# Second layer's key and query weights multiplied with the feature projection on the chip, inside the first layer's routing

## What was changed

The product of a projection weight and the feature projection is a weight itself. The kernel after computes Wk P and Wq P, each 1024x1024, and the two joined biases during the first layer's routing: `joined(n)` is half of 128 of the 1024 rows, four f32 matmuls of 128x128 into one of the two banks of `PA`; ScalarE copies it to a ring of four buffers in the arena, and SyncE stores it to DRAM (`pw_d`) in rows of 512 bytes. The weights come as they are, in eight 512 KB loads for the keys, queued when the last aggregation matmuls are done, and eight for the queries, each after the copy of the key block that held its place. Six groups stand ahead of the gates, one in each rank step but two, the last eight and the biases behind the ranks. In the second layer the keys are projected by rows with the joined weight straight to features (bias and relu on VectorE), and the products of keys and values stand inside the key projection and, for the last quarter, after the first bank of the query projection. The queries are projected by columns straight to features. Both feature-product stages are gone, and the two factors 1/8 go into `kvbd` as 1/64.

```diff
@@ -60,6 +60,8 @@
 BOTH = 32
 EARLY = 4
 YRING = 8
+JRING = 4
+JOINED = 2 * 2 * KD
 
 
 B1 = 0
...
@@ -265,7 +269,14 @@
         def kv_acc(pr):
             return PA if pr % 2 == 0 else PS[:, 0:2, :]
         kvbd = PT[:, :, P:2 * P]
-        pbd = PT[:, :, 0:P]
+        pbd = F[:, B1 + KD * D:B1 + KD * D + D].rearrange("p (k c) -> p k c", c=P)
+        pb_row = F[0:1, B1 + (KD + 1) * D:B1 + (KD + 2) * D]
+
+        def natural(j):
+            return F[:, B1 + j % KD * D:B1 + (j % KD + 1) * D]
+
+        def joined_stage(j):
+            return F[:, KVO + j % JRING * D:KVO + (j % JRING + 1) * D]
         gcn_b = F[:, PTO:PTO + D]
         degs = F[:, PTO:PTO + T]
         deg_dst, deg_src, deg_tile = (F[:, PTO + a * GROUPS:PTO + (a + 1) * GROUPS] for a in range(3))
...
@@ -556,7 +571,37 @@
                         if bias:
                             bias_end.append(v.n)
 
-            def linear_cols():
+            def joined(n):
+
+                j, half = divmod(n, 2)
+                pr = j % KD
+                if n == 0:
+                    pe.wait_ge(p1_in, 16)
+                if half == 0:
+                    pe.wait_ge(nat_in[pr], 16 * (j // KD + 1))
+                if n >= 2:
+                    pe.wait_ge(jw_copied, n - 1)
+                for k in range(4):
+                    mm = pe.matmul(PA[:, half, k * P:(k + 1) * P],
+                                   natural(j)[:, (4 * half + k) * P:(4 * half + k + 1) * P], pbd[:, pr, :],
+                                   start=True, stop=True)
+                mm.then_inc(jw_full, 1)
+
+            def joined_biases():
+
+                pe.wait_ge(small_in, 32)
+                for half in range(2):
+                    pe.wait_ge(jw_copied, JOINED - 1 + half)
+                    for q in range(4):
+                        mm = pe.matmul(PA[0:1, half, q * P:(q + 1) * P], bcol[:, 0, 4 * half + q:4 * half + q + 1],
+                                       pbd[:, 4 * half + q, :], start=True, stop=True)
+                    mm.then_inc(jw_full, 1)
+                pe.wait_ge(jw_copied, JOINED + 1)
+                for pr in range(KD):
+                    mm = pe.matmul(PA[:, 0, 2 * pr:2 * pr + 2], pbd[:, pr, :], bcol[:, :, pr], start=True, stop=True)
+                mm.then_inc(jw_full, 1)
+
+            def linear_cols(between):
 
                 for q in range(NQ):
                     u = unit("split")
...
@@ -883,6 +929,7 @@
 
             pe.wait_ge(dmax_ready, 1)
             either(neighbours_rows)
+            mark["agg0"] = v.n
             turn_scores(0, NB - 3)
             route_pair(0, NB - 2)
             turn_pair(0, NB - 1)
@@ -891,6 +938,9 @@
             turn_scores(0, NB - 1)
 
 
+            pe.wait_ge(sm_in, 1)
+            for n in range(6):
+                joined(n)
             pe.wait_ge(gates_ready, 1)
             gts = rbf[0:R, 1024:1024 + 3 * NT * E].rearrange("p (a i e) -> p a i e", a=3, e=E)
             for a in range(3):
@@ -914,53 +964,58 @@
                         mm = pe.matmul(choice_gates(n)[0:R, c0:c0 + cn], gatesT[:, 2 + k, i * R:(i + 1) * R],
                                        gatesT[:, part, c0:c0 + cn], start=(part == 0), stop=(part == 1))
                 mm.then_inc(rank_full, 1)
+                if n % 10 != 9:
+                    joined(6 + n - n // 10)
             pe.wait_ge(rank_used, rank_ops[2 * NT - 1])
+            for n in range(24, JOINED):
+                joined(n)
+            joined_biases()
             row_tokens(0)
+            pe.wait_ge(jw_copied, JOINED + 3)
             experts(0)
 
 
             linear_rows("v1", lead=lambda b: lead_norm(b, 2 * NT, rows(B1)))
-            pe.wait_ge(small_in, 32)
-            linear_cols()
-            pe.wait_ge(v_free, v.n)
-            pe.wait_ge(p1_in, 16)
-            mark["kp1"] = v.n
-            for n in range(2 * NT + 2):
-                if n < 2 * NT:
-                    i, half = divmod(n, 2)
-                    bank = v.take(pe)
-                    for q in range(4):
-                        pr = 4 * half + q
-                        mm = pe.matmul(bank[0:R, q * P:(q + 1) * P], cols(B3)[:, pr, i * R:(i + 1) * R],
-                                       pbd[:, pr, :], start=True, stop=True)
-                    mm.then_inc(v_full, 1)
-                if n >= 2:
-                    m = n - 2
-                    i, half = divmod(m, 2)
-                    pe.wait_ge(v_free, mark["kp1"] + m + 1)
-                    for q in range(4):
-                        pr = 4 * half + q
-                        mm = pe.matmul(PA[:, half, q * P:(q + 1) * P], RB[0:R, m % 4, q * P:(q + 1) * P],
-                                       rows(B1)[:, i, pr * P:(pr + 1) * P], start=(i == 0 and q == 0),
-                                       stop=(i == NT - 1), skip_group_check=True)
+
+
+            def key_products(pairs, b):
+
+                for i in (2 * b, 2 * b + 1):
+                    for pr in pairs:
+                        mm = pe.matmul(PA[:, pr // 4, pr % 4 * P:(pr % 4 + 1) * P],
+                                       rows(B3)[:, i, pr * P:(pr + 1) * P], rows(B1)[:, i, pr * P:(pr + 1) * P],
+                                       start=(i == 0 and pr % 4 == 0), stop=(i == NT - 1), skip_group_check=True)
+                return mm
+
+            def quarter_before(n):
+
+                q, b = divmod(n, NB)
+                if q:
+                    if n == NB:
+                        pe.wait_ge(v_free, mark["k1"])
+                    pe.wait_ge(kr_done, (q - 1) * NB + b + 1)
+                    key_products((2 * q - 2, 2 * q - 1), b)
+
+            linear_rows("k1", between=quarter_before)
+
+            def last_quarter(n):
+
+                if n == 0:
+                    pe.wait_ge(kr_done, NQ * NB)
+                    for b in range(NB):
+                        mm = key_products((KD - 2, KD - 1), b)
                     mm.then_inc(kp_used, 1)
-            linear_cols()
-            pe.wait_ge(v_free, v.n)
+
+            mark["q1"] = v.n
+            linear_cols(last_quarter)
             pe.wait_ge(kvbd_ready, NH)
-            mark["qp1"] = v.n
-            for n in range(3 * KD + 2):
-                if n < 3 * KD:
-                    pr, c = divmod(n, 3)
-                    c0, cn = CH[c]
-                    pe.matmul(v.take(pe)[:, 0:cn], pbd[:, pr, :], cols(B3)[:, pr, c0:c0 + cn],
-                              start=True, stop=True).then_inc(v_full, 1)
-                if n >= 2:
-                    m = n - 2
-                    pr, c = divmod(m, 3)
-                    pe.wait_ge(v_free, mark["qp1"] + m + 1)
-                    pe.matmul(s.take(pe)[:, 0:CH[c][1]], kvbd[:, pr, :], RB[:, m % 4, 0:CH[c][1]],
-                              start=True, stop=True).then_inc(s_full, 1)
-            mark["qp1_s"] = s.n
+            for n in range(3 * KD):
+                pr, c = divmod(n, 3)
+                c0, cn = CH[c]
+                if c == 0 and pr % 2 == 0:
+                    pe.wait_ge(v_free, mark["q1"] + (pr // 2 + 1) * (T // AC))
+                pe.matmul(s.take(pe)[:, 0:cn], kvbd[:, pr, :], cols(B3)[:, pr, c0:c0 + cn],
+                          start=True, stop=True).then_inc(s_full, 1)
             linear_rows("wo1")
             mark["xl_wo1"] = count["piece"]
 
@@ -1033,6 +1088,24 @@
                     sp.wait_ge(xn_ready, (1 + 2 * layer) * NT + i + 1)
                     spread(sp, xn_d[i * R:(i + 1) * R, :], xn_tile(layer, i), xn_rt[b])
                     spread(sp, acc[layer][i * R:(i + 1) * R, :], rows((B3, B1)[layer])[:, i, :], acc_init[layer])
+                if layer == 0 and b == NB - 2:
+                    sp.wait_ge(v_full, mark["agg0"])
+                    for pr in range(KD):
+                        sp.dma_start(natural(pr), A["L1_mix_Wk"][pr * P:(pr + 1) * P, :]).then_inc(nat_in[pr], 16)
+                if layer == 0 and b == NB - 1:
+                    sp.dma_start(pbd, A["L1_mix_P"]).then_inc(p1_in, 16)
+
+            def store_joined():
+
+                for j in range(2 * KD):
+                    sp.wait_ge(jw_copied, 2 * (j + 1))
+                    pr = j % KD
+                    sp.dma_start(pw_d[j // KD][:, pr * P:(pr + 1) * P].rearrange("(k p) c -> p k c", p=P),
+                                 joined_stage(j).rearrange("p (k c) -> p k c", c=P)).then_inc(jw_st[j % JRING], 16)
+                    if j < KD:
+                        sp.dma_start(natural(j), A["L1_mix_Wq"][j * P:(j + 1) * P, :]).then_inc(nat_in[j], 16)
+                sp.wait_ge(jw_copied, JOINED + 2)
+                sp.dma_start(pb_d, pb_row).then_inc(pb_st, 16)
 
             def counts(then=None):
                 for c in range(T // AC):
@@ -1112,6 +1185,7 @@
             square(up_w[0], 0)
             store_normed(0, NB - 2)
             store_normed(0, NB - 1)
+            store_joined()
             for e in range(E):
                 if e:
                     square(up_w[e], 0)
```

(100 more changed lines are left out.)

## What the kernel has to compute

```python
# layer 1, mix
def _feature_map(t, P):
    proj = jnp.einsum('bhsd,hmd->bhsm', t, P)
    return jax.nn.relu(proj) * (1.0 / math.sqrt(P.shape[1]))
b, s, dim = x.shape
h, m, hd = P.shape

def split_heads(y):
    return y.reshape(b, s, h, hd).transpose(0, 2, 1, 3)
q = split_heads(x @ Wq.T + bq)
k = split_heads(x @ Wk.T + bk)
v = split_heads(x @ Wv.T + bv)
q_prime = _feature_map(q, P)
k_prime = _feature_map(k, P)
kv = jnp.einsum('bhsm,bhsd->bhmd', k_prime, v)
attn = jnp.einsum('bhsm,bhmd->bhsd', q_prime, kv)
attn = attn.transpose(0, 2, 1, 3).reshape(b, s, dim)
return attn @ Wo.T + bo
...
# layer 0, ffn: the routing
probs = jax.nn.softmax(x @ router_gate, axis=-1)
topw, topi = jax.lax.top_k(probs, K)
topw = topw / (topw.sum(-1, keepdims=True) + 1e-09)
gates = jnp.zeros((T, E), x.dtype).at[jnp.arange(T)[:, None], topi].set(topw)
top_g, tok_idx = jax.lax.top_k(gates.T, cap)
xe = x[tok_idx]
```

## Baseline

| | |
|---|---|
| time, median of 3 | 3207.25 us (3206.21 to 3208.53) |
| profiled execution | 3205.25 us, span 3203.5 us |
| mean granted TensorE clock | 0.97 of full |
| TensorE busy | 2997.8 us (94%) |
| VectorE busy | 2019.6 us (63%) |
| ScalarE busy | 1266.0 us (40%) |
| GpSimd busy | 454.2 us (14%) |
| chain that ended last | TensorE 85%, VectorE 8%, issue 2%, ScalarE 2%, DMA 1% |
| DMA over the span | 344.39 MB, mean 108 GB/s |

### Its profile

How to read it: one execution, slowest core, us unless ns; L and a number is a source line. 1 busy time by engine, 2 the same in 40 slices (tenths; PEclk the granted TensorE clock), 3 DMA queues, 4 the chain that set the end, 5 groups by cost and what they waited for, 6 DMA issues and landing times.

```text
span 3203.5 us, 52951 instructions
## 1 busy us (share of the span) xinstructions
PE 2997.8 (94%) x22168; PEld 2749.1 (86%) x22168; DVE 2019.6 (63%) x3533; ACT 1266.0 (40%) x2173; POOL 454.2 (14%) x328
## 2 busy tenths in 40 slices
PE   6999999999999699999699999999999999979997
PEld 6998898379986598898599998899999999968887
DVE  7986477977886744444466665676355653656665
ACT  4463055444421034433354434444134521425554
POOL 1034443443000111211100000000000000002222
PEclk9999999999999799999899999999999999989999
DMA  8322112123044256654721000363322333248997
GB/s 276 104 59 44 1 17 58 1 55 82 1 115 138 48 159 180 180 155 134 194 90 36 31 29 29 105 158 89 95 82 67 101 80 105 92 134 233 263 266 211
DMA packets 261917, 344.39 MB, mean 108 GB/s; under 512 B 40706, under 2 KB 223016, under 8 KB 259988
## 3 DMA queue, kind: packets, MB, share of 16 engines
q1 hardware_dynamic: 169511, 211.56, 22.0%
q0 software_dynamic: 43312, 77.14, 12.2%
q10 hardware_dynamic: 48829, 51.86, 5.5%
HBM read 264.10 MB, written 76.40 MB: 106 GB/s over the span
## 4 chain that ended last, share of the span: by engine, by line
PE 85%; DVE 8%; issue 2%; ACT 2%; DMA 1%; SPq 0%; ACTq 0%; POOL 0%; DVEq 0%; POOLq 0%
PE PV L489 18%; PE PV L491 17%; PE PV L490 17%; PE PV L602 5%; PE PS L489 3%; PE PS L491 3%; PE PS L490 3%; PE PV L872 3%; PE PA L639 1%; PE PV L778 1%; PE PA L793 1%; PE PS L793 1%; PE PV L818 1%; DVE b L2037 1%; PE PA L833 1%
## 5 line engine op out<-in xcount | busy, mean ns | idle before, releaser
L489 PE MATMUL PV<-WH,b_split 128*125 128x256 f32 (+2 forms) x3708 | 1078.7, 291 | 53.7 <-DVE b_split L1737 34.0
L490 PE MATMUL PV<-WH,b_split 128*125 128x256 f32 (+2 forms) x3708 | 1065.7, 287 | 0.0
L491 PE MATMUL PV<-WH,b_split 128*125 128x256 f32 (+2 forms) x3708 | 1065.3, 287 | 0.3 <-issue 0.3
L1737 DVE TENSOR_TENSOR b_split<-b,b_split 128x500 fp32r<-128x500 f32 x1040 | 687.4, 676 | 397.6 <-ACT b_split L1332 379.6
L1332 ACT CAST b_split<-b 128x500 fp32r<-128x500 f32 x1040 | 626.5, 612 | 747.9 <-PE PV L491 723.9
L489 PEld LDWEIGHTS PV<-WH,b_split 128*125 128x125 f32 (+2 forms) x3708 | 690.8, 186 | 76.5 <-issue 31.1
L490 PEld LDWEIGHTS PV<-WH,b_split 128*125 128x125 f32 (+2 forms) x3708 | 693.5, 187 | 9.9
L491 PEld LDWEIGHTS PV<-WH,b_split 128*125 128x125 f32 (+2 forms) x3708 | 690.7, 186 | 12.0 <-issue 0.7
L1726 DVE TENSOR_TENSOR WH<-WS,WH 128x1024 fp32r<-128x1024 f32 x292 | 344.3, 1220 | 116.2 <-ACT WH L1322 115.0
L1322 ACT CAST WH<-WS 128x1024 fp32r<-128x1024 f32 x292 | 291.6, 1050 | 155.2 <-PE PV L602 141.8
L489 PE MATMUL PV<-b_split,WH 128*128 128x250 f32 (+3 forms) x1136 | 334.5, 294 | 0.5 <-issue 0.5
(11 more groups left out here) (290 smaller groups left out, 3567.5 us busy)
## 6 DMA issues: line engine op xcount, KB each, us to landing
WS<-in_L_ffn_w SPq DMA_DIRECT2D x46, 1024.0 KB
WH<-at_d SPq DMA_DIRECT2D x15, 1093.8 KB
WS<-in_L_ffn_gate_w SPq DMA_DIRECT2D x16, 1024.0 KB
WS<-in_L_ffn_up_w SPq DMA_DIRECT2D x16, 1024.0 KB
WS<-in_L_ffn_down_w SPq DMA_DIRECT2D x16, 1024.0 KB
b<-key_d POOLq DMA_DIRECT2D x4, 2560.0 KB, 9.3
WS<-in_L_mix_Wv SPq DMA_DIRECT2D x8, 1024.0 KB
WS<-in_L_mix_Wk SPq DMA_DIRECT2D x8, 1024.0 KB
```

The lines of the kernel that those rows point to most:

```text
L489: pe.matmul(o, a[0], b[0], start=start, stop=False, **kw)
L490: pe.matmul(o, a[0], b[1], start=False, stop=False, **kw)
L491: return pe.matmul(o, a[1], b[0], start=False, stop=stop, **kw)
L1737: ve.tensor_tensor(lo, src, hi.bitcast(F32), ALU.subtract).then_inc(xl_done, 1)
```

## A guess before measuring

TensorE was taken to bound the kernel where the change acts, its key and query stages running without gaps. The terms -37 + 6 + 1 + 5 + 7 + 3 gave -15 us, 3192 us, between 3177 and 3208.

## On the chip

| | before | after |
|---|---|---|
| time, median | 3207.11 us (3203.62 to 3209.5) | 3201.01 us (3196.2 to 3204.0) |
| profiled execution | 3205.25 us, span 3203.5 us | 3200.76 us, span 3198.9 us |
| mean granted TensorE clock | 0.97 of full | 0.97 of full |

The account below looks back on a forecast made before the run.

Parts of the forecast that it names:

- the routing of the first (+22): First layer's routing, where the joined groups run: added terms of +6, +1, +5, +7 and +3 us.
- nothing moves where no line was changed: Stretches outside the second layer's mix and the first layer's routing: the sum gave them no term.
- 37 us go in the key and query stages: Second layer's mix: feature products of 17.5 us (keys) and 16.8 us (queries) go, with about 3 us of edge waits.
- The last pair's stores wait behind 4.2 MB of key weights, +7: Head of the routing: key weights take 14 us ahead of the stores that the scores wait for; +7 us.
- 18 rank steps, +6: Routing's rank steps: a joined group in 18 of them makes TensorE the limit, 0.2 to 0.43 us a step; +6 us.
- Six groups ahead of the gates, +1: Routing ahead of the gates: six joined groups take 5.2 us beside VectorE's chain, which took about as long; +1 us.
- The last eight groups and the biases, +5: Ahead of the token product: about 10 us of groups and bias steps, of which VectorE's preparation hides 5 us; +5 us.
- Waits on the ring of stores, +3: Joined weights stored in 512-byte rows through a ring of four: +3 us allowed for waits.
- the strongest way to the other side: Slow 512-byte stores and reloads stall TensorE and queue first expert's weights: 25 us more, about 3217 us; slower 0.11.

## Afterwards

### Why the forecast was right in direction and wrong in size

The forecast was 3192 us, 15 us less than before. The kernel took 3201.01 us, 6.1 us less. Its sum had terms for the mix of the second layer (-37) and for the routing of the first (+22) and put every other stretch at nothing.

**The main cause of the small gain is outside the sum.** That step, that nothing moves where no line was changed, failed. The change takes 29.7 us out of the second layer's mix and adds 11.4 us to the first layer's routing. Another 11.3 us go in the first layer's experts, from 426.9 to 438.2 us, though their 2388 matmuls are the same. The cause is the place of their code: the new work puts 594 TensorE instructions ahead of them, 82 more than a multiple of 256. The kernel before with 82 idle instructions in front (waits on a semaphore that has its value) had the experts at 436.3 us and took 3216.23 us, 10 us more. The changed kernel with only its code moved, by such instructions too, had them at 428.2 us and took 3188.85 us, 12 us less. In all, four kernels with the code of the experts at the offset of the kernel before, modulo 256, took 426.9 to 428.5 us there, and three with 82 more took 436.3 to 439.0 us, with the joined work and without it on both sides. So about 10 of the 11.3 us are the code's place; what the last 1 to 2 us are was not isolated. The forecast had no term for it. With the code so placed the time lies 3 us below the forecast, but that it comes so close is in part luck, since two other errors cancel (below).

How it costs that much is seen in the experts of the two kernels. Before, two stalls of 2.21 and 3.02 us that nothing in the profile explains; after, five of 3.48, 2.85, 2.69, 1.06 and 2.48 us. The profile puts the one of 3.48 us down to VectorE, which in the kernel before does that work only behind the same matmul. TensorE's idle time grows by 7.8 us and its busy time by 3.7 us, since the first stall is followed by a stretch at a low clock:

```profile
1143.80:1156.00 12.20, 12.20 (x60) 12.12 (x60) 2.17 (x4) 1.07 (x3) 0.00 (x0) 0.78 0.25 87
```

That is the kernel after from 1143.80 to 1156.00 us, granted clock 0.78, so partly at 1.2 and partly at 2.4 GHz, with TensorE never idle; the whole stretch has 0.98 and before 0.99. The clock does not fall behind each stall: behind the one of 2.85 us it is 1.00.

The Trainium skill, Runtime: NRT & Kernel Launch, section Instruction fetch mechanics, says that instruction memory is refilled in blocks of 16 KiB, 256 instructions, by the sequencer's own DMA queue, and that a taken branch to a target outside of the current window of two pages forces a fetch before execution can go on. The trace agrees with the block: 3.33 MB in 203 packets are 16.4 KB each, and with 768 instructions more ahead, three times 256, the two stalls are back at the same places. A fetch stands next to each large stall, too. In the kernel after, instruction packets start at 1140.70, 1243.64, 1288.04 and 1337.92 us, before at 1266.14 and 1316.20 us: between 0.3 us ahead of and 0.8 us behind the start of each of the six stalls over 2 us, and TensorE goes on 1.3 to 1.9 us after the packet has ended. With one such packet every 12 us (36 in the 437.8 us of the experts) that is no chance; most of them cost nothing. The stall of 1.06 us has none so near. (The packets do not name their engine; TensorE has 45170 of the 53160 instructions.) That these fetches stand behind branches is argued and not shown: the experts branch over code for blocks of several sizes, but no row shows a branch next to a stall.

**"37 us go in the key and query stages" was too large: 29.7.** The forecast took out the feature products of the keys (17.5 us), those of the queries (16.8 us) and 3 us of waits at the edges. The query side gave what was said: from the first product behind the query projection to the first product of the output projection it is 17.6 us instead of 34.5, 16.9 less. The key side did not: from the start of the key projection to that same first product it is 246.9 us instead of 261.1, 14.2 less, though 17.5 us of products and two waits of 0.77 us are gone. The first reason is a new wait. VectorE scales the 16 blocks of `kvbd` there (4.01 us, 0.25 us each), then does a unit's low part (2.36 us) and only then the low part of the piece on which the query projection waits, and TensorE stalls 2.37 us. The same 16 small instructions took 4.02 us before without stalling TensorE; they now stand straight in front of that low part. The forecast counted only TensorE. The second reason is the clock behind that stall. In the kernel after, and then in the new mix without any joined work:

```profile
1889.20:1895.00 5.80, 5.80 (x36) 5.80 (x37) 3.69 (x7) 1.22 (x2) 0.00 (x0) 0.71 0.55 181
```

```profile
1865.80:1871.20 5.40, 5.40 (x46) 5.40 (x47) 4.03 (x8) 1.83 (x3) 0.00 (x0) 1.00 0.61 194
```

The same wait of 2.37 us is followed by 36 matmuls in 5.8 us at a granted clock of 0.71 in the one and by 46 in 5.4 us at 1.00 in the other, and from the first query unit to the first product with `kvbd` it is 120.6 against 119.0 us. That kernel gained 32.6 us in the mix, so the mix's form alone falls short of 37 by more than 4 us. Of the 2.9 us that are lost when the joined work stands before it, 1.6 us are this clock, 0.7 us lie in the value projection and 0.6 us in a longer wait in the output projection (1.81 us instead of 1.24). Why the clock falls in the one and not in the other is open.

**"The last pair's stores wait behind 4.2 MB of key weights, +7": near in size (+5.5), wrong in mechanism.** The forecast had the read of the scores wait for these stores. The scores were later by 5.5 us, but it is TensorE that was late. It stalls 2.93 us from 1020.56 us while it waits for nothing that the profile names, and the next eight matmuls take 6.35 us instead of 3.55 us. The window of those eight in the kernel after:

```profile
1024.00:1030.30 6.30, 6.30 (x18) 2.00 (x17) 0.00 (x0) 0.00 (x0) 0.00 (x0) 0.55 1.02 374
```

The DMA share is 1.02, the granted clock 0.55 (before, 1.00), so nearly all at 1.2 GHz. With the loads queued later both are gone, 17.13 us from turn to scores as before (17.14), and with the code moved by 174 instructions the stall stays at 2.59 us. It comes from the traffic, then, and not from the place of the code. That it acts by holding back a fetch of instructions fits all seven traces: the instruction packet due here starts 3.0 to 3.7 us behind the turn of the last pair but one in the four kernels that have no key weights queued ahead of it, and 5.9 to 6.1 us in the three that have, and these three stall, for 2.59 to 2.93 us.

**"18 rank steps, +6" was +3.3.** A step is TensorE's limit as said, 2.04 us against 1.85, so 0.2 us a step. The range given was 0.2 to 0.43 us a step, so this is its low end. A joined group adds 0.44 us of former idle time and 0.19 us to a step, 0.63 us, less than the 0.87 us slot of the key stage that the forecast took for it.

**"Six groups ahead of the gates, +1" was -0.9.** From the scores to the first rank product it is 13.92 us instead of 14.79. VectorE's chain hid the groups, and TensorE's own work behind them got faster. Before, it had idled 6.53 us ahead of the gates, and the granted clock was 0.50 over the next 8.4 us; after, with the joined groups in that idle time, it was 1.00, and the first ten matmul instructions of the gates took 1.23 us instead of 2.25. From them to the first rank product it is 7.4 us instead of 8.4, which is the gain.

**"The last eight groups and the biases, +5" was +5.9.** This was well estimated: 7.74 us and 3.6 us, 11.38 us in all to the token product instead of 5.43.

**"Waits on the ring of stores, +3" was 0.** No joined group waits for a store. Of the strongest way to the other side, 25 us more for slow transfers in 512-byte pieces, nothing was seen. The forecast put the stores and reloads at 12.6 MB; two matrices of 4.2 MB stored and loaded again are 16.8 MB, and only the stores go in 512-byte rows. Neither changed the sum.

The routing was thus forecast at +22 us and gave +11.4; the mix at -37 and gave -29.7. These errors nearly cancel (-10.6 and +7.3). With the experts' +11.3 and +2.4 in the rest, the -15 of the forecast become the -4.6 us by which the spans of the two profiled executions differ. The near cancelling of the first two is luck. What turned the forecast gain into less than half of it is the 11.3 us in the experts.

### What to carry to other kernels

A stretch that the diff doesn't touch can still lose its 10 us where code in front of it grows: compare the two traces by milestones over the whole span, not only where the change acts, and count the instructions added ahead of branching code. If an untouched stretch with the same instructions got longer, shift the kernel before by the same number of idle instructions; that one run tells the place of the code from everything else. Then look in the trace for packets of the instruction queue beside the stalls that nothing releases. Work moved into another engine's waits has to be priced together with the place that small instructions on the other engines get by it, and with the transfers that it starts.

### What the runs showed of the hardware

- 82 instructions that do nothing, at the start of TensorE's program, made a kernel 10 us slower (3216.23 against 3206.17 us), 9.4 us of it in a stretch that begins over 1100 us later. By 38 us into the kernel nothing is left of what they cost at the start; 174 cost 6.4 us there.
- The large stalls beside an instruction packet last 2.2 to 3.6 us. Some are followed by a stretch at a lower granted clock (0.78 over 12 us, or 0.55 over 6.3 us), which can cost as much again: the 5.5 us at the head of the routing are a stall of 2.93 us, 0.45 us of which were there before, and 2.80 us of slower matmuls. Behind others the clock stays at 1.00, and the same stall in the second layer, 1.64 us in the kernel after and 1.73 us with the code placed, was followed by 1.00 in the one and by 0.72 over 6.2 us in the other.
- 4.2 MB of loads that fill the queues stalled TensorE although it used none of them: an instruction packet due there started 3 us later. The stores of the joined weights in 512-byte rows, and their reloads, cost TensorE no wait.
- Ten small matmul instructions took 2.25 us at a granted clock of 0.50, behind 6.53 us in which TensorE idled, and 1.23 us at 1.00 when other matmuls filled that time.
